# Summing scan products in pairs on GpSimd, and gating out of PSUM on VectorE

### What does this kernel compute?

```python
def step(h, inp):
    dt_t, B_t, C_t, x_t = inp
    h = h * jnp.exp(dt_t[..., None] * A) + (dt_t * x_t)[..., None] * B_t[:, None, :]
    return (h, jnp.einsum('nds,ns->nd', h, C_t))      # sum over 16 states s
...
y = ys.transpose(1, 0, 2) + xc * D                    # the skip
y = y * jax.nn.silu(z)                                # the gate
return y @ out_proj_W.T
```

### What does the change do?

GpSimd, after the product of the second step of a pair, adds it in place into the first step's buffer; TensorE then sums one buffer for the pair. Steps 14 and 15 of each unit, and the steps 38 to 69 of an image, are summed one at a time as before, which leaves 28 pairs among the 96 steps of an image. A pair's sum is issued 3 slots-of-a-step behind its second step, a single one 2 behind as before. `hs` has 6 buffers in place of 5; six small tiles of L3 move into the shared `work` tile for that. The skip is written back into `PY`, and VectorE itself multiplies `sz` by `PY` into `yz`; GpSimd's gate is gone.

```diff
-        NH = 5
+        NH = 6
...
-        cT = sb("cT", [C, C])
...
+        cT, m2T, lg, lg2, at, gw = (at_work(4352 + C * k, C, C) for k in range(6))
...
-        def scan_pe_y(pe, n):
...
-            pe.wait_ge(S("scan_hc"), n + 1)
-            if s == 0 and n:
-                pe.wait_ge(S("scan_y_left"), n // DS)
+        ALONE = range(38, 70)
+
+        def paired(n):
+
+            return n % DS < DS - 2 and n not in ALONE
+
+        sums = {}
+        summed = {}
+        for n in range(STEPS):
+            if not paired(n):
+                sums.setdefault(n + Y_LAG, []).append((n,))
+            elif n % 2:
+                sums.setdefault(n + PAIR_LAG, []).append((n - 1, n))
...
+        def scan_pe_y(pe, steps):
+
+            n = steps[0]
+            if len(steps) == 2:
+                pe.wait_ge(S("scan_pair"), pairs_at[steps[1]])
+            else:
+                pe.wait_ge(S("scan_hc"), n + 1)
+            if n % DS == 0 and n:
+                pe.wait_ge(S("scan_yz"), n // DS)
             for t in range(DT_T):
-                ins = nc.tensor.matmul(PY[:, t, :], ident[:], hs[:, n % NH, t, :], start=(s == 0), stop=(s == DS - 1))
+                ins = nc.tensor.matmul(PY[:, t, :], ident[:], hs[:, n % NH, t, :], start=(n % DS == 0), stop=(steps[-1] % DS == DS - 1))
             ins.then_inc(S("scan_y"), 1)
...
-                dve.wait_ge(S("scan_y"), n - NH + 1)
+                dve.wait_ge(S("scan_y"), summed[n - NH])
...
+            if n in pairs_at:
+                pool.wait_ge(S("scan_hc"), n + 1)
+                nc.gpsimd.tensor_tensor(hs[:, (n - 1) % NH], hs[:, (n - 1) % NH], hs[:, n % NH], ALU.add).then_inc(S("scan_pair"), 1)
...
-                ins = nc.vector.scalar_tensor_tensor(yz[:, t, :], xc[:, t, half(hf)], dcols[:, 1, t:t + 1], PY[:, t, :],
-                                                     ALU.mult, ALU.add)
-            ins.then_inc(S("scan_y_left"), 1)
-
-        def scan_pool_gate(pool, k):
-            pool.wait_ge(S("scan_y_left"), k + 1)
-            nc.gpsimd.tensor_tensor(yz[:], yz[:], sz[:, :, half(k % 2)], ALU.mult).then_inc(S("scan_yz"), 1)
+                nc.vector.scalar_tensor_tensor(PY[:, t, :], xc[:, t, half(hf)], dcols[:, 1, t:t + 1], PY[:, t, :],
+                                               ALU.mult, ALU.add).then_inc(S("scan_skip"), 1)
+            dve.wait_ge(S("scan_skip"), DT_T * (k + 1))
+            nc.vector.tensor_tensor(yz[:], sz[:, :, half(hf)], PY[:], ALU.mult).then_inc(S("scan_yz"), 1)
```

More of the change, by code:

```diff
@@ L719, in conv_stack_kernel @@
         STEPS = UNITS * DS
+        Y_LAG, PAIR_LAG = 2, 3
         def step_of(n):
@@ L751, in scan_pe_bc @@
               .then_inc(S("scan_bc"), 1)
-        def scan_pe_y(pe, n):
-            i, hf, s = step_of(n)
-            pe.wait_ge(S("scan_hc"), n + 1)
-            if s == 0 and n:
-                pe.wait_ge(S("scan_y_left"), n // DS)
+        ALONE = range(38, 70)
[8 more added lines that the diff above has]
+                sums.setdefault(n + PAIR_LAG, []).append((n - 1, n))
+        for m in sorted(sums):
+            for steps in sums[m]:
+                count = max(summed.values(), default=0) + 1
+                for n in steps:
+                    summed[n] = count
+        pairs_at = {n: 1 + sum(paired(m) for m in range(1, n, 2)) for n in range(1, STEPS, 2) if paired(n)}
+        def scan_pe_y(pe, steps):
[6 more added lines that the diff above has]
+                pe.wait_ge(S("scan_yz"), n // DS)
             for t in range(DT_T):
-                ins = nc.tensor.matmul(PY[:, t, :], ident[:], hs[:, n % NH, t, :], start=(s == 0), stop=(s == DS - 1))
+                ins = nc.tensor.matmul(PY[:, t, :], ident[:], hs[:, n % NH, t, :], start=(n % DS == 0), stop=(steps[-1] % DS == DS - 1))
             ins.then_inc(S("scan_y"), 1)
@@ L814, in scan_pool @@
                                     cc[:, q % NC, n % PER].unsqueeze(1).broadcast_to([128, DT_T, HALF]), ALU.mult).then_inc(S("scan_hc"), 1)
+            if n in pairs_at:
+                pool.wait_ge(S("scan_hc"), n + 1)
+                nc.gpsimd.tensor_tensor(hs[:, (n - 1) % NH], hs[:, (n - 1) % NH], hs[:, n % NH], ALU.add).then_inc(S("scan_pair"), 1)
         def scan_dve_skip(dve, k):
             i, hf = k // 2, k % 2
-            dve.wait_ge(S("scan_y"), DS * (k + 1))
+            dve.wait_ge(S("scan_y"), summed[DS * (k + 1) - 1])
             if k:
@@ L839, in scan_dve_keep @@
             nc.vector.tensor_tensor(ym[rows, half(hf)], ym[rows, half(hf)], PB[rows, :], ALU.add).then_inc(S("scan_out"), 1)
-        Y_LAG, SKIP_LAG, GATE_LAG, OUT_LAG, KEEP_LAG = 2, 3, 3, 4, 5
+        SKIP_LAG, GATE_LAG, OUT_LAG, KEEP_LAG = 3, 3, 4, 5
         BC_AHEAD, DA_AHEAD = 1, 2
@@ L857, in scan_pe @@
             else:
-                if 0 <= n - Y_LAG < STEPS:
-                    scan_pe_y(pe, n - Y_LAG)
+                for steps in sums.get(n, []):
+                    scan_pe_y(pe, steps)
                 if unit_end(n, OUT_LAG) is not None:
@@ L885, in scan_gp @@
                     scan_pool(pool, n)
-                if unit_end(n, GATE_LAG) is not None:
-                    scan_pool_gate(pool, unit_end(n, GATE_LAG))
         def l1b_pe(pe):
```

### What did one profiled run look like?

The page is one execution under the profiler, slowest core; times in us unless marked ns, Lnnn a source line. Parts: engine busy times, 40 slices in busy tenths (PEclk is TensorE's granted clock), DMA queues, the critical chain, the costliest instruction groups (busy, mean ns, idle before and its releaser), DMA issues. The chain is left out here.

```text
span 17449.9 us, 148892 instructions
## 1 busy us (share of the span) xinstructions
PE 13544.6 (78%) x45110; PEld 5743.3 (33%) x45110; DVE 13762.1 (79%) x16228; ACT 9153.4 (52%) x14169; POOL 10810.3 (62%) x6179
## 2 busy tenths in 40 slices
PE   6777787777787777887777877778877778777786
PEld 3333333333333333333333333333333333333332
DVE  4888877888877888778877788887788777888875
ACT  4555555555555555555555555555555555555553
POOL 3666655666656666556666566665566665666655
PEclk8888888888888888888888888888888888888887
DMA  1121111212111211112121112111121211121111
GB/s 51 61 68 64 65 62 57 69 63 69 63 61 61 69 63 63 63 57 69 63 68 62 61 61 68 64 63 63 59 68 64 68 62 61 62 67 64 63 64 47
DMA packets 393264, 1100.01 MB, mean 63 GB/s; under 512 B 59507, under 2 KB 116597, under 8 KB 392231
## 3 DMA queue, kind: packets, MB, share of 16 engines
q1 hardware_dynamic: 392361, 1089.18, 19.2%
HBM read 930.35 MB, written 46.33 MB: 56 GB/s over the span
## 5 line engine op out<-in xcount | busy, mean ns | idle before, releaser
L813 POOL TENSOR_TENSOR hs<-hs,cc 128x1024 f32<-128x1024 f32 x3072 | 7285.0, 2372 | 3359.1 <-DVE hs L800 3234.3
L760 PE MATMUL PY<-hs,ident 128*128 128x512 f32 x12288 | 7072.1, 706 | 623.5 <-POOL hs L813 518.5
L777 ACT ACTIVATE da<-dt,neg_a 128x512 f32<-128x512 f32 x6144 | 4198.8, 715 | 5281.2 <-DVE hs L800 4431.4
L760 PEld LDWEIGHTS PY<-hs,ident 128*128 128x128 f32 x12288 | 2649.5, 222 | 3593.1 <-issue 2547.7
L787 DVE TENSOR_TENSOR PD<-u,PBB 128x512 f32<-128x512 f32 x3072 | 2125.9, 692 | 1128.1 <-PE PBB L750 952.7
L750 PE MATMUL PBB<-bc_s,sel 96*128 96x512 bf16 x3072 | 1305.5, 427 | 1665.3 <-DVE hs L800 1456.2
L788 DVE TENSOR_TENSOR PBB<-u,PBB 128x512 f32<-128x512 f32 x3072 | 2113.4, 688 | 0.0
L809 POOL COPY carry<-hs 128x2 f32<-128x2 f32 x1536 | 339.0, 221 | 2798.6 <-DVE hs L800 2798.6
L800 DVE TENSOR_TENSOR_SCAN hs<-da,carry,PD 128x512 f32<-128x512 f32 x1536 | 1955.3, 1273 | 2.9
L800 DVE TENSOR_TENSOR_SCAN hs<-da,carry,PBB 128x512 f32<-128x512 f32 x1536 | 1924.8, 1253 | 0.0
L800 DVE TENSOR_TENSOR_SCAN hs<-da,PD 128x512 f32<-128x512 f32 x1536 | 1860.3, 1211 | 3.7 <-ACT da L777 0.7
(11 more groups left out here) (214 smaller groups left out, 16652.8 us busy)
## 6 DMA issues: line engine op xcount, KB each, us to landing
cc<-c_rows SPq DMA_DIRECT2D x1536, 512.0 KB, 3.7
work<-f_rows SPq DMA_DIRECT2D x396, 256.0 KB, 4.0
work<-xp SPq DMA_DIRECT2D x396, 54.0 KB, 1.9
f_rows<-work SPq DMA_DIRECT2D x33, 416.0 KB
st<-xn SPq DMA_DIRECT2D x99, 128.0 KB, 2.4
x_back<-x_kept SPq DMA_DIRECT2D x33, 384.0 KB, 4.4
f_rows<-work SPq DMA_DIRECT2D x33, 384.0 KB
sq<-zc SPq DMA_DIRECT2D x396, 32.0 KB, 1.9
```

Source lines behind the costliest of these rows:

```text
L760: ins = nc.tensor.matmul(PY[:, t, :], ident[:], hs[:, n % NH, t, :], start=(s == 0), stop=(s == DS - 1))
L777: nc.scalar.activation(da[:, n % NS, t, :], dt[:, t, half(hf)], ACT.Exp, scale=neg_a[:, t, s:s + 1]) \
L813: nc.gpsimd.tensor_tensor(hs[:, n % NH], hs[:, n % NH], cc[:, q % NC, n % PER].unsqueeze(1).broadcast_to([128, DT_T, HALF]), ALU.mult).the ...
```

### How long did it take before?

| what | value |
|---|---|
| the profiled execution's own time | 17451.69 us |
| its span in the trace | 17449.9 us |
| TensorE (PE) matmul busy | 13544.6 us, 78% |
| VectorE (DVE) busy | 13762.1 us, 79% |
| GpSimd (POOL) busy | 10810.3 us, 62% |
| ScalarE (ACT) busy | 9153.4 us, 52% |
| granted TensorE clock, mean | 0.857 |

### What happened to the run time?

Slower: a run takes 1.8% more time than it did.

The changed kernel takes 17761.72 us (median of 4 runs, 17743.1 to 17772.04) against 17445.5 us for the kernel before, measured beside it: a ratio of 1.0177, with a 95% interval of 1.0164 to 1.0189. It is slower, by about 316 us, and outside the forecast range.

A forecast was written before the change was run, and what follows sets the result against it. The prediction had VectorE and TensorE share the limit, with VectorE limiting the paired stretches after the change. From 17447 us it took off 870 returned and added 273 for the gate: about 16850 us, range 16450 to 17280.

The forecast's parts named there:

- What TensorE's saved time returns: In the paired stretches: of 2062 us of y sums dropped from TensorE, some 870 us, 42%, come off the time.
- the clock slipping a little: In the paired stretches: with TensorE idler, its clock may slip from 0.92 towards 0.84.
- 1606 us of VectorE's waits for TensorE: Bound on the return: waits of 953 us at the B row, 351 at the projection, 302 at the last sums.
- the 351 us at the residual add: VectorE's wait for TensorE, called the projection's in the prediction: 351 us of the 1606 us bounding the return.
- GpSimd's adds go into its idle time: Outside the involution: 896 adds, about 2125 us, fit where GpSimd is busy only 49 of 88 us.
- its rival: GpSimd frees `hs` buffers late, VectorE waits 1.3 us per pair, 1165 us: about 18015 us; chance of slower 0.10.
- The gate: At each unit's end: 192 gates add about 273 us to VectorE, nearly all on the path, removing the GpSimd trip.

### Why was the prediction wrong?

The main cause of the slower time is the pair adds on GpSimd: with them left out (and the first product of each pair left out of the sum) the kernel took 17532.93 us, 229 us less than the changed kernel's 17761.72, of the 316 us lost. The reason why nothing stood against this loss is TensorE's clock, which fell when TensorE was given less to do (0.854 with the gate alone, 0.796 with the pairs and no adds). Taken one after the other, the gate costs 30 us (17447.83 to 17477.55), the pairs without their adds 55 us (to 17532.93) and the adds 229 us (to 17761.72). With idle matmuls that hold the clock up (below), the kernel with the adds was still slower than the kernel before, 17588.57 for 17455.15 us.

**What TensorE's saved time returns: the step that failed first.** The prediction took 870 us of the 2062 us of sums shed by TensorE as returned to the time, with the clock slipping a little. The 870 us were a judgement within 1606 us of VectorE's waits for TensorE, and no row gives them. Of these waits, the 351 us at the residual add were for the most part not TensorE's load: with the gate moved to VectorE and all sums left on TensorE, that wait fell to 66 us. Even without the adds' cost, the pairing returned less than nothing: the kernel with the gate alone and no pairs took 17477.55 us, the one with pairs but no adds 17532.93 us, 55 us more. The mean granted clock went from 0.854 to 0.796 between the two. In the changed kernel it was 0.787, and in the first 8 steps of an image it fell from 0.76 to 0.58; there TensorE did 40 matmul records for 52 in the same 27 us, and VectorE, idle for 0.5 and 1.2 us there in two images of the kernel before, was idle for almost 4.

TensorE's stream has gaps, many of them where its B matmuls wait for VectorE's scans, and the shed sums lengthened them. With the gate alone TensorE was idle for 3809 us of the span, with pairs and no adds for 4757 us; the B matmuls' rows in these two show their part (last figure, us):

```profile
L746 PE MATMUL PBB<-bc_s,sel 96*128 96x512 bf16 x3072 | 1331.4, 436 | 1801.5 <-DVE hs L819 1593.6
```

```profile
L746 PE MATMUL PBB<-bc_s,sel 96*128 96x512 bf16 x3072 | 1387.5, 455 | 2185.2 <-DVE hs L819 1975.7
```

That the clock is the way the gain was lost was tested by giving TensorE idle work: two matmuls of zero weights in 14 steps of the first 40 of each image brought the clock from 0.787 to 0.823 and the time down to 17588.57 us. Without the adds the same idle work brought the clock from 0.796 to 0.834, TensorE's idle time from 4757 to 4232 us and the time from 17532.93 to 17333.49 us, 144 us under the gate alone. VectorE's own work did not get shorter by it (28 us more busy): the gain is 244 us less idle time on VectorE (3559.5 to 3315.6). An idle matmul feeds nothing and can by itself only delay what stands behind it, so a higher clock is the one way to less time that the profile shows; the clock was not set by hand, and 0.823 or 0.834 is not the 0.857 of the kernel before, so what the shed sums would return at an unchanged clock stays open.

The Trainium skill, TensorE: Matmul & The Clock Gate, Part 1, says that the gate's default is the half rate and that activity releases it. The trace agrees: in the first 8 steps of an image the changed kernel has 0.58 with the gaps, and 0.65 and 0.70 in two images with idle matmuls in the gaps.

**The forecast was also too even over the image.** Where the clock stayed up, pairing paid: in steps 78 to 85 of an image it was 0.95 (0.98 before) and the steps took 40.88 us for 43.97 (42.90 with the gate alone, 38.64 with pairs and no adds). In the first 46 steps the time went from 253.2 to 269.3 us (258.9 with the gate alone), in the rest from 280.1 to 274.1 (275.4). With idle matmuls in the later steps too, 23 steps an image in place of 14, they cost nearly as much there (7.4 us an image) as they gave in the first part (8.1): 17748.51 us.

**GpSimd's adds go into its idle time: wrong.** The prediction gave them no price in the sum, since GpSimd was busy only 49 of 88 us where they go, and had them delay VectorE only in its rival, by late buffers. The adds took 2131.8 us, as foreseen (2125), and VectorE's scans waited for no buffer (6.3 us before all their groups in the whole span): the slower time, which had a chance of 0.10, did not come by the way that the rival named. The cost came another way. Three of VectorE's instructions that read two SBUF operands ran longer while GpSimd added: a 96x1 operation of the group norm went from 311 to 940 ns on average with the adds, two of the preparation from 1357 to 1582 and from 681 to 919 ns, 172 us in all. Of the 132 group norm operations in the changed kernel, 96 took over 0.4 us; each of these began while a pair add was under way and ended within 0.15 us of it. A 96x96 scaling of the channel attention went the other way, from 2342 to 1131 ns, 40 us in all. In sum VectorE was busy 134 us more with the adds and idle 89 us more; the preparation of `u`, queued on GpSimd among the adds, made it wait 78 us more. The scans, with one operand in PSUM, did not change (1272 ns). The adds' total price of 229 to 255 us is measured; its split is read from the trace.

The Trainium skill, SBUF — State Buffer, "Who interferes with whom", says that a VectorE instruction with two SBUF inputs contends with a GpSimd instruction that reads SBUF. The rows of the three instructions agree.

**The gate: mis-sized.** The prediction charged 273 us for it, nearly all on the path. It took 234.3 us of VectorE's time, but the trip through GpSimd that it replaces had held up the residual add for 351 us, and that wait fell to 66; alone, the gate cost 30 us (with the sixth buffer and the moved tiles, which that kernel keeps). Beside the pairs it even paid: with pairs and the gate left on GpSimd, the kernel took 17887.49 us, 126 us more than the changed one.

### What carries over to other kernels?

Before counting on time taken off TensorE, look at its granted clock stretch by stretch: where its stream already has gaps, less work can mean a lower clock and the same busy time (here 27 us for 40 matmul records as for 52), and the engines that wait for it gain nothing. Free time on GpSimd is not free for VectorE, if VectorE has instructions with two SBUF operands in the path, however small they are: price the added GpSimd time by what those instructions lose. And try work of this kind by stages of the loop: the same change gained 3 us in eight of an image's 96 steps (78 to 85) and lost 4 us in another eight (0 to 7).

### What did the runs show of the hardware?

Adding 448 sums' worth of matmuls that compute nothing made a kernel 173 us faster (17761.72 to 17588.57 us), and another, without the adds, 199 us faster (17532.93 to 17333.49 us). A VectorE instruction on 96 single elements, 0.3 us on average without the adds, took 1.28 us with a 2.34 us GpSimd add under way, and ended with it. And in the changed kernel a y sum of four matmul records typically took 1.88 us where the granted clock was 1.00 and 3.62 us where it was 0.50.
